# Half of a centring moved from VectorE to ScalarE, and two output blocks gathered in one fp32 product each

## The chip, the cores and the metric

The kernel runs on one core of a Trainium2 chip. The metric is the device time of one execution in microseconds, here the median of three runs. The engines are TensorE (PE in the rows, its weight loads PEld), VectorE (DVE), ScalarE (ACT), GpSimd (POOL) and SyncE (SP), which issues nearly all transfers.

## The reference

A one-layer tower over 2048 token ids from a vocabulary of 128, width 512. Because every token with the same id has the same hidden row, the kernel computes one row for each of the 128 ids and spreads the rows to the tokens at the end.

```python
h = rms_norm(rms_norm(emb_table[ids], norm_weight) @ proj.T)         # token part
h = h + attention(layernorm(h))                                      # q, k, v, softmax, w_out
h = h + moe(layernorm(h))     # 8 experts, top 2, silu(gate) * up, down (512 -> 704 -> 512)
```

## The kernel before

**Layout.** The 128 partitions are the 128 ids. Everything up to the output is a 128 x 512 matrix, worked in column halves of 256 where a step feeds TensorE. Weights arrive as fp32 from HBM. ScalarE writes a rounded part (`hi`, type fp32r) and VectorE the remainder (`lo = raw - hi`), and TensorE forms hi\*hi + hi\*lo + lo\*hi in fp32r in place of one fp32 product. Each engine has its own instruction list, written out by hand; semaphores order the engines against each other, and within an engine the order is that of the code.

**The start (0 to 35 us).** TensorE projects the embeddings into `ps_h[0]` (in `ps_x`) and `ps_h[1]` (in `ps_acc`), L764. VectorE takes the moments (L581, L583), which gives `mean`, and writes `x1 = ps_h - mean`, one half after the other (L586). TensorE turns each half of `x1` as soon as it is there (`turn`, L736, which waits on `x1_ready`), ScalarE rounds the turned half to `x1T_hi` (`turned_hi_half`, L402) and VectorE takes `x1T_lo` (L601). Around these lie ScalarE's roundings of the attention weights (`qkv_hi`, L388, twelve pieces of 512 columns: three before `x1T_hi`, nine behind it) and VectorE's remainders (`qkv_lo`, L576, six of 1024 columns). Then ScalarE scales the value product by `k_x1` (`qkv_scaled`, L392), which needs GpSimd's `scales` (L346). GpSimd's stream between its constants and L346 is empty.

**The middle (35 to 134 us).** Sixteen gate and up units (L883), then eight down units (L915): four for the left 272 output columns, four for the right 240. The left columns' sum ends in `acc[0]`, the right columns' in `acc[1]`.

**The end.** `GATHERS` is the list of 26 gathers: 0 to 15 are the sixteen token blocks of the left columns, 16 to 25 those of the right columns (blocks 0 and 1 alone, then pairs, then 14 and 15 alone). `LEFT` is 16. The left ones are put between the right down units. For the right ones ScalarE rounds `acc[1]` to `row_hi` (L493), VectorE takes `row_lo` (L726), and TensorE multiplies each by a one-hot matrix of the ids (`gather`, L929: hi and lo, fp32r, into one of six banks in turn). ScalarE copies the even gathers out of PSUM (L274), VectorE the odd ones (L276), and SyncE stores each as in `STORES` (L326):

```python
STORES = [[0, 1, 2, 3], [4, 5, 6, 7], [8, 9, 10, 11], [12, 13, 14, 15],
          [16], [17], [18], [19], [20, 21], [22, 23], [24, 25]]
```

`onehot` is declared fp32r and holds 0 and 1. `x1` is read last when `h2_hi` and `h2_lo` are made from it (units 6 and 7), so it is free at the end.

Of the kernel before, what the change touches and what calls it, by code (L numbers as in the profile page):

```python
# [18 lines left out]
F32 = mybir.dt.float32  # L19
# [3 lines left out]
ALU = mybir.AluOpType  # L23
ACT = mybir.ActivationFunctionType
AX = mybir.AxisListType

P = 128
# [9 lines left out]
def tower_program(nc, ids, embT, cols, rows, projT, wqkvT, woT, gate_up, down_left, down_right, out):  # L37
    T = out.shape[0]
    DC = embT.shape[1]
    D = DC * P  # L40
    TB = T // P
    EXPERTS, HALVES, _, _, _, HALF = gate_up.shape
    GATES = EXPERTS * HALVES
    SPP = 2 * HALVES
# [9 lines left out]
    OUT_COLS = [down_left.shape[3], down_right.shape[3]]  # L54
# [12 lines left out]
    with ExitStack() as ctx:  # L67
        def sb(name, shape, dt=F32):
            return ctx.enter_context(nc.sbuf_tensor(name, shape, dt))

        def sem(name):
            return ctx.enter_context(nc.semaphore(name))
# [8 lines left out]
        onehot = sb("onehot", [P, T], F32R)  # L81
# [54 lines left out]
        x1 = sb("x1", [P, D])  # L136
# [11 lines left out]
        x2 = x1  # L148
        inter = qkvT[:, :, :, :].rearrange("p a c v -> p (a c v)")[:, 0:SPP * HALF]

        row_hi, row_lo = (t[:, :, :].rearrange("p c v -> p (c v)") for t in (x2T_hi, x2T_lo))

        def st(i, n=1):
            return stat[:, i:i + n]
# [4 lines left out]
        spare, bn_halves = st(34, 2), st(36, 12)  # L159
        hb_sum, hb_mean, h2_mean, squares, minus_rinv = st(48, 2), st(50), st(52), st(54, 2), st(56)  # L160
        k_scale, k_bias = st(57), st(58, DC)
        mean, var, s_h, k_x1 = mv[:, 0:1], mv[:, 1:2], scales[:, 0:1], scales[:, 1:2]
        logits, expd, routing, top, marked, comb = (router[:, i, :] for i in range(6))

# [15 lines left out]
        ps_h = [ps_x[:, 0:HW], ps_acc[:, 0:HW]]  # L180
# [3 lines left out]
        gather_bank = [ps_gu[:, 0], ps_gu[:, 1], ps_gu[:, 2], ps_gu[:, 3], ps_t[:, 0], ps_t[:, 1]]  # L184
        GATHER_BANKS = len(gather_bank)
        half_cols = [slice(0, HW), slice(HW, D)]
        acc = [ps_acc[:, 0:OUT_COLS[0]], ps_x[:, 0:OUT_COLS[1]]]
# [3 lines left out]
        LEFT = sum(n == 0 for n, _, _ in GATHERS)  # L191
# [21 lines left out]
        embT_squared, sumsq_done, embT_scaled, projected = (  # L213
            sem(n) for n in ("embT_squared", "sumsq_done", "embT_scaled", "projected"))
        moments, c0_ready, scale_step, scales_ready = (
            sem(n) for n in ("moments", "c0_ready", "scale_step", "scales_ready"))
        x1_ready, hb_ready, x1_turned, x1T_hi_ready, x1T_lo_ready = (
            sem(n) for n in ("x1_ready", "hb_ready", "x1_turned", "x1T_hi_ready", "x1T_lo_ready"))
        wqkv_hi_done, wqkv_lo_done = sem("wqkv_hi_done"), sem("wqkv_lo_done")
        gate_split = sem("gate_split")  # L220
        qkv_done, qkv_ready, q_turned, k_turned, v_turned, q_ready, k_ready, v_ready = (
# [13 lines left out]
        hi_done, lo_done, unit_done = sem("hi_done"), sem("lo_done"), sem("unit_done")  # L235
        silu_done, inter_done = sem("silu_done"), sem("inter_done")
        turned, turned_hi, turned_lo = sem("turned"), sem("turned_hi"), sem("turned_lo")
        row_hi_ready, row_lo_ready = sem("row_hi_ready"), sem("row_lo_ready")
        gathered, even_out, odd_out, stored = sem("gathered"), sem("even_out"), sem("odd_out"), sem("stored")

        def hi_count(u, k):
# [24 lines left out]
        def copy_out(eng, i, done):  # L266

            n, j, blocks = GATHERS[i]
            src = gather_bank[i % GATHER_BANKS][:, 0:blocks * OUT_COLS[n]].rearrange("p (j d) -> p j d", j=blocks)
            eng.wait_ge(gathered, i + 1)  # L270
            eng.wait_ge(hi_done, unit_split(UNITS - 3 + 2 * n))
            eng.wait_ge(lo_done, unit_split_lo(UNITS - 3 + 2 * n))
            if done is even_out:
                eng.activation(staged[n][:, j:j + blocks, :], src, ACT.Copy).then_inc(done, 1)  # L274
            else:
                eng.tensor_copy(staged[n][:, j:j + blocks, :], src).then_inc(done, 1)  # L276
# [53 lines left out]
        @block.gpsimd  # L330
        def _(pool):
            pool.memset(ident_b[:], 0.0).then_inc(zeroed, 1)
            pool.memset(ident[:], 0.0).then_inc(zeroed, 1)
            pool.wait_ge(zeroed, 2)

            for square, n in ((ident_b, TB), (ident, P)):
                pool.affine_select(out=square[:], in_=square[:], compare_op=ALU.not_equal, fill=1.0,
                                   base=0, pattern=[[-1, n]], channel_multiplier=1).then_inc(consts, 1)
            pool.iota(row_index[:], [[0, 1]], base=0, channel_multiplier=1,
                      allow_small_or_imprecise_dtypes=True).then_inc(consts, 1)  # L340
            pool.memset(exponent[:], -0.5).then_inc(consts, 1)
            pool.memset(ones[:], 1.0).then_inc(consts, 1)

            pool.wait_ge(scale_step, 3)
            pool.wait_ge(consts, 4)
            pool.tensor_tensor(scales, u2, exponent[:], ALU.pow).then_inc(scales_ready, 1)  # L346

            pool.wait_ge(squared, 2)
            pool.tensor_scalar(u3, squares[:, 0:1], squares[:, 1:2], LN_EPS, ALU.add, ALU.add).then_inc(squared, 1)
            pool.wait_ge(squared, 3)  # L350
            pool.tensor_tensor(k2, u3, exponent[:, 0:1], ALU.pow).then_inc(k2_ready, 1)
# [3 lines left out]
        def _(act):  # L355
# [29 lines left out]
            def qkv_hi(part, landed, chunks):  # L385
                act.wait_ge(landed, 16)
                for c in chunks:
                    act.activation(wqkv_hi[part][:, c], (wv, wq, wk)[part][:, c], ACT.Copy).then_inc(wqkv_hi_done, 1)  # L388
# [7 lines left out]
            act.wait_ge(consts, 2)  # L396
            act.activation(ident_r[:], ident[:], ACT.Copy).then_inc(ident_ready, 1)
            qkv_hi(0, wv_in, range(3))

            def turned_hi_half(dst, n, source, count, ready):  # L400
                act.wait_ge(source, count)
                act.activation(dst[:, 2 * n:2 * n + 2, :], ps_t[:, n, 0:HW].rearrange("p (c v) -> p c v", v=P),  # L402
                               ACT.Copy).then_inc(ready, 1)
# [86 lines left out]
            for i in range(0, LEFT, 2):  # L490
                copy_out(act, i, even_out)
            act.wait_ge(unit_done, UNITS)
            act.activation(row_hi[:, out_cols[1]], acc[1], ACT.Copy).then_inc(row_hi_ready, 1)  # L493
            for i in range(LEFT, len(GATHERS), 2):
                copy_out(act, i, even_out)
# [3 lines left out]
        def _(dve):  # L499
# [82 lines left out]
            dve.wait_ge(moments, 2)  # L582
            dve.bn_aggr(mv, bn_halves).then_inc(moments, 1)  # L583
            dve.wait_ge(moments, 3)
            for n in range(2):
                dve.tensor_scalar(x1[:, half_cols[n]], ps_h[n], mean, None,  # L586
                                  ALU.subtract).then_inc(x1_ready, 1)

            dve.wait_ge(sumsq_done, 1)
            dve.tensor_scalar(c0, sumsq, RMS_EPS / D, RMS_EPS * RMS_EPS, ALU.mult,  # L590
# [142 lines left out]
        def _(pe):  # L733
            def turn(dst, src, done, chunks=DC):
                for c in range(chunks):
                    ins = pe.transpose(dst[:, c * P:(c + 1) * P], src[:, c * P:(c + 1) * P], ident[:])  # L736
                ins.then_inc(done, 1)
# [13 lines left out]
            for j in range(TB):  # L751
                ins = pe.matmul(ps_gu[:, j // 4, (j % 4) * P:(j % 4 + 1) * P],  # L752
                                ident_b[:, j:j + 1].to_broadcast([P, P]), ids_b[:], start=True, stop=True)
# [7 lines left out]
            for n in range(2):  # L761
                pe.wait_ge(proj_in[n], 16)
                for c in range(DC):
                    ins = pe.matmul(ps_h[n], embT_w[:, c], proj_half[n][:, c], start=(c == 0),  # L764
                                    stop=(c == DC - 1))
# [5 lines left out]
            for c in range(DC):  # L771
                ins = pe.matmul(sumsq_wide, embT_sq[:, c], ones[:].to_broadcast([P, P]), start=(c == 0),
                                stop=(c == DC - 1))
            ins.then_inc(sumsq_done, 1)
            keep_busy(3, ps_gu[:, 2], HW)
            for n in range(2):
                pe.wait_ge(x1_ready, n + 1)
                turn(ps_t[:, n], x1[:, half_cols[n]], x1_turned, 2)
            keep_busy(2, ps_gu[:, 2], HW)

# [38 lines left out]
            for c in range(DC):  # L819
                pe.wait_ge(k_ready, c // 2 + 1)  # L820
                ins = pe.matmul(scores, qkvT[:, 1, c], qkvT[:, 2, c], start=False, stop=(c == DC - 1))
# [97 lines left out]

            def gather(i):  # L920
                n, first, blocks = GATHERS[i]
                pe.wait_ge(row_lo_ready, n + 1)
                if i >= GATHER_BANKS:

                    pe.wait_ge(even_out if i % 2 == 0 else odd_out, (i - GATHER_BANKS) // 2 + 1)
                for k in range(blocks):
                    token = (first + k) * P
                    for part in (row_hi, row_lo):
                        ins = pe.matmul(gather_bank[i % GATHER_BANKS][:, k * OUT_COLS[n]:(k + 1) * OUT_COLS[n]], onehot[:, token:token + P],  # L929
                                        part[:, out_cols[n]], start=(part is row_hi), stop=(part is row_lo))  # L930
                ins.then_inc(gathered, 1)
# [15 lines left out]
            for i in range(LEFT, len(GATHERS)):  # L947
                gather(i)
# [48 lines left out]
```

## Time and profile before

| | us |
|---|---|
| median of 3 runs | 144.89 (144.59 to 145.18) |
| profiled execution, its own time | 145.25 |
| its span, first to last instruction | 143.5 |
| PE busy | 135.7 (95%) |
| DVE busy | 120.7 (84%) |
| ACT busy | 105.4 (73%) |
| POOL busy | 3.9 (3%) |

The profiled execution's own time is 1.75 us more than its span (what lies ahead of the first and behind the last instruction). The mean granted TensorE clock is 0.999 of full speed. Times in the rows are microseconds from the span's start. A busy share is an average over stages; what an edit is worth is read where the edit is.

### The profile page before, as it was taken

The numbers are of one execution on the slowest core, as the hardware profiler recorded it, in microseconds if no ns is written. First come the engines' busy times: TensorE is split into PE (matmuls) and PEld (weight loads), VectorE is DVE, ScalarE is ACT, GpSimd is POOL, SyncE is SP. The second block draws the span as 40 slices with busy tenths as digits, with TensorE's granted clock in tenths as the row PEclk, the third lists the DMA queues.
The fourth block names the chain that finished last, engine by engine and source line by source line (L and its number), as shares of the span: only waits on it lengthen the run. The fifth ranks groups of instructions, "written<-read, shape, count | busy, mean of one in ns | idle before, by whom it ended". The sixth has DMA issues, their size and how long they took to land.

```text
span 143.5 us, 2524 instructions
## 1 busy us (share of the span) xinstructions
PE 135.7 (95%) x904; PEld 126.8 (88%) x904; DVE 120.7 (84%) x186; ACT 105.4 (73%) x188; POOL 3.9 (3%) x14
## 2 busy tenths in 40 slices
PE   7999999999999999999999999999999999999750
PEld 2896686779999999999999999999999999999650
DVE  2949996889999999989999999999999999622260
ACT  3237977869999888898987788998997689122340
POOL 2000400003000000000000000000000000000000
PEclk9999999999999999999999999999999999999999
DMA  3998999996869899999999899999989900367096
GB/s 101 409 423 357 360 426 432 414 421 292 301 224 358 339 327 371 314 325 389 330 374 330 325 412 320 330 407 378 373 362 339 408 35 0 116 235 249 25 311 237
DMA packets 9595, 44.76 MB, mean 312 GB/s; under 512 B 864, under 2 KB 4976, under 8 KB 6256
## 3 DMA queue, kind: packets, MB, share of 16 engines
q1 hardware_dynamic: 9440, 44.58, 82.0%
q8 instruction: 7, 0.11, 0.3%
q10 hardware_dynamic: 144, 0.02, 0.1%
q14 instruction: 4, 0.03, 0.1%
HBM read 40.41 MB, written 4.19 MB: 311 GB/s over the span
## 4 chain that ended last, share of the span: by engine, by line
PE 89%; ACT 5%; DVE 2%; issue 1%; DVEq 0%; ACTq 0%
PE ps_gu L883 41%; PE ps_acc L915 12%; PE ps_x L915 10%; PE ps_gu L929 3%; PE ps_t L894 3%; PE ps_gu L852 3%; PE ps_acc L743 3%; PE ps_gu L789 3%; PE ps_t L929 2%; ACT interT_hi L388 2%; ACT slot_hi L388 1%; PE ps_x L764 1%; PE ps_acc L764 1%; PE ps_gu L752 1%; PE ps_t L736 1%; PE ps_gu L809 1%
## 5 line engine op out<-in xcount | busy, mean ns | idle before, releaser
L366 ACT ACTIVATE slot_hi<-raw 128x704 fp32r<-128x704 f32 x64 | 46.8, 788 | 0.0
L883 PE MATMUL ps_gu<-slot_hi,x1T_hi 128*128 128x352 f32 x120 | 39.8, 332 | 0.0
L883 PE MATMUL ps_gu<-slot_hi,x1T_lo 128*128 128x352 f32 x120 | 38.8, 324 | 0.0
L883 PE MATMUL ps_gu<-slot_lo,x1T_hi 128*128 128x352 f32 x120 | 38.8, 323 | 0.0
L518 DVE TENSOR_TENSOR slot_lo<-raw,slot_hi 128x1408 fp32r<-128x1408 f32 x24 | 38.2, 1625 | 0.5 <-ACT slot_hi L366 0.4
L510 DVE TENSOR_TENSOR slot_lo<-raw,slot_hi 128x816 fp32r<-128x816 f32 (+3 forms) x32 | 26.0, 886 | 0.0
L368 ACT ACTIVATE slot_hi<-raw 128x816 fp32r<-128x816 f32 (+3 forms) x32 | 22.8, 783 | 1.8 <-PE ps_acc L915 1.0
L883 PEld LDWEIGHTS ps_gu<-slot_hi,x1T_hi 128*128 128x128 f32 x120 | 22.6, 188 | 0.1
L883 PEld LDWEIGHTS ps_gu<-slot_lo,x1T_hi 128*128 128x128 f32 x120 | 22.6, 188 | 0.0
L883 PEld LDWEIGHTS ps_gu<-slot_hi,x1T_lo 128*128 128x128 f32 x120 | 22.6, 188 | 0.0
L506 DVE TENSOR_TENSOR slot_lo<-raw,slot_hi 128x704 fp32r<-128x704 f32 x16 | 13.7, 884 | 0.2 <-ACT slot_hi L366 0.2
L374 ACT ACTIVATE qkv<-ps_gu,stat 128x352 f32<-128x352 f32 x16 | 8.8, 553 | 6.7 <-PE ps_gu L883 6.7
L915 PE MATMUL ps_acc<-slot_hi,interT_hi 128*128 128x272 f32 x44 | 12.9, 292 | 0.0
L915 PE MATMUL ps_acc<-slot_lo,interT_hi 128*128 128x272 f32 x44 | 12.7, 288 | 0.0
L915 PE MATMUL ps_acc<-slot_hi,interT_lo 128*128 128x272 f32 x44 | 12.6, 287 | 0.0
L915 PE MATMUL ps_x<-slot_lo,interT_hi 128*128 128x240 f32 x44 | 12.1, 276 | 0.0
L915 PE MATMUL ps_x<-slot_hi,interT_hi 128*128 128x240 f32 x44 | 12.1, 275 | 0.0
L915 PE MATMUL ps_x<-slot_hi,interT_lo 128*128 128x240 f32 x44 | 12.1, 275 | 0.0
L532 DVE SCALAR_TENSOR_TENSOR qkvT<-qkv,router,ps_gu 128x352 f32<-128x352 f32 x16 | 9.2, 576 | 0.0
L276 DVE COPY raw<-ps_gu 128x272 f32<-128x272 f32 (+2 forms) x9 | 4.3, 483 | 5.2 <-PE ps_gu L929 5.1
L274 ACT ACTIVATE raw<-ps_gu 128x272 f32<-128x272 f32 (+2 forms) x9 | 3.8, 429 | 6.6 <-PE ps_gu L929 6.4
L915 PEld LDWEIGHTS ps_x<-slot_lo,interT_hi 128*128 128x128 f32 x44 | 8.4, 190 | 0.0
(174 smaller groups left out, 222.9 us busy)
## 6 DMA issues: line engine op xcount, KB each, us to landing
raw<-gate_up SPq DMA_DIRECT2D x15, 1408.0 KB, 8.0
raw<-down_left SPq DMA_DIRECT2D x4, 1496.0 KB, 8.0
raw<-down_right SPq DMA_DIRECT2D x4, 1320.0 KB, 6.7
raw<-wqkvT SPq DMA_DIRECT2D x3, 1024.0 KB, 8.8
out<-raw SPq DMA_DIRECT2D x4, 544.0 KB, 3.2
raw<-gate_up SPq DMA_DIRECT2D x2, 704.0 KB, 10.8
raw<-projT SPq DMA_DIRECT2D x2, 512.0 KB, 4.3
wo<-woT SPq DMA_DIRECT2D x1, 1024.0 KB, 13.9
```

Of the source, the lines that this page charges most:

```text
L366: act.activation(gate_part(slot_hi, u)[:, k, :, 0:HALF], gate_raw(u, k), ACT.Copy).then_inc(hi_done, 1)
L368: act.activation(down_part(slot_hi, u, k), down_raw(u, k), ACT.Copy).then_inc(hi_done, 1)
L374: act.activation(silu[:, u % 2], ps_gu[:, 2 * (u % 2), 0:HALF], ACT.Silu, scale=k2).then_inc(silu_done, 1)
L388: act.activation(wqkv_hi[part][:, c], (wv, wq, wk)[part][:, c], ACT.Copy).then_inc(wqkv_hi_done, 1)
L506: dve.tensor_tensor(gate_part(slot_lo, u)[:, k, :, 0:HALF], gate_raw(u, k), gate_part(slot_hi, u)[:, k, :, 0:HALF].bitcast(F32), ALU.subtr ...
L510: dve.tensor_tensor(down_part(slot_lo, u, k), down_raw(u, k), down_part(slot_hi, u, k).bitcast(F32), ALU.subtract).then_inc(lo_done, 1)
L518: dve.tensor_tensor(slot_lo[:, u % SPLIT, 0:GATE_COLS].rearrange("p (c n) -> p c n", n=HALF + EXPERTS)[:, 2 * k:2 * k + 4, 0:HALF], raw[:, ...
L532: dve.scalar_tensor_tensor(out=inter[:, s * HALF:(s + 1) * HALF], in0=silu[:, u % 2], scalar=comb[:, e:e + 1], in1=ps_gu[:, 2 * (u % 2) + ...
L743: pe.matmul(bank[:, 0:n_cols], zeros[:].to_broadcast([P, P]), zeros[:].to_broadcast([P, n_cols]), start=True, stop=True)
L883: ins = pe.matmul(ps_gu[:, 2 * (u % 2) + g, 0:HALF], x[:, c], w[:, c, g, 0:HALF], start=(c == 0 and n == 0), stop=(c == DC - 1 and n == 2))
L915: ins = pe.matmul(acc[n], x[:, pair * CHUNKS + c], w[:, c], start=False, stop=(last and c == b - 1 and m == 2))
L929: ins = pe.matmul(gather_bank[i % GATHER_BANKS][:, k * OUT_COLS[n]:(k + 1) * OUT_COLS[n]], onehot[:, token:token + P], part[:, out_cols[n] ...
```

## The change

Two edits that have nothing to do with each other.

1. The second half of `x1` is written by ScalarE, as `ps_h[1] + minus_mean`, where VectorE wrote it after the first half. GpSimd makes `minus_mean` (128 x 1) from `mean` as its first instruction after its constants. The two halves get a semaphore each.
2. Behind the last down unit ScalarE first copies `acc[1]` unrounded to `row` (in `x1`'s space) and then rounds it to `row_hi` as before. Gathers 16 and 17 wait for `row` and not for `row_lo`, and are one product each in plain fp32 (`onehot` read as fp32). Gathers 18 to 25 are as before.

```diff
+        row = x1[:, 0:OUT_COLS[1]]
+        minus_mean = st(62)
 POOL
+            pool.wait_ge(moments, 3)
+            pool.tensor_scalar(minus_mean, mean, -1.0, None, ALU.mult).then_inc(mean_negated, 1)
             pool.wait_ge(scale_step, 3)
 ACT
             qkv_hi(0, wv_in, range(3))
+            act.wait_ge(mean_negated, 1)
+            act.wait_ge(projected, 2)
+            act.activation(x1[:, half_cols[1]], ps_h[1], ACT.Identity, bias=minus_mean).then_inc(x1_half_ready[1], 1)
...
             act.wait_ge(unit_done, UNITS)
+            act.activation(row, acc[1], ACT.Copy).then_inc(row_ready, 1)
             act.activation(row_hi[:, out_cols[1]], acc[1], ACT.Copy).then_inc(row_hi_ready, 1)
 DVE
-            for n in range(2):
-                dve.tensor_scalar(x1[:, half_cols[n]], ps_h[n], mean, None,
-                                  ALU.subtract).then_inc(x1_ready, 1)
+            dve.tensor_scalar(x1[:, half_cols[0]], ps_h[0], mean, None,
+                              ALU.subtract).then_inc(x1_half_ready[0], 1)
 PE
             for n in range(2):
-                pe.wait_ge(x1_ready, n + 1)
+                pe.wait_ge(x1_half_ready[n], 1)
                 turn(ps_t[:, n], x1[:, half_cols[n]], x1_turned, 2)
...
             def gather(i):
                 n, first, blocks = GATHERS[i]
-                pe.wait_ge(row_lo_ready, n + 1)
+
+                whole = i in (LEFT, LEFT + 1)
+                if whole:
+                    pe.wait_ge(row_ready, 1)
+                else:
+                    pe.wait_ge(row_lo_ready, n + 1)
...
-                for k in range(blocks):
+                if whole:
+                    ins = pe.matmul(gather_bank[i % GATHER_BANKS][:, 0:OUT_COLS[n]],
+                                    onehot[:, first * P:(first + 1) * P].bitcast(F32), row, start=True, stop=True)
+                for k in range(0 if whole else blocks):
```

ScalarE's instructions at the start, before: three roundings, then the two `x1T_hi` halves (`x1_turned` counts TensorE's turns).

```order
5 L388 ACTIVATE interT_hi<-raw 128x512 [waits wv_in]
6 L388 ACTIVATE interT_hi<-raw 128x512 x2
7 L402 ACTIVATE x1T_hi<-ps_t 128x256 [waits x1_turned] x2
8 L388 ACTIVATE interT_hi<-raw 128x512 [waits wv_in]
9 L388 ACTIVATE interT_hi<-raw 128x512 [waits wq_in]
```

And with the change (the same lines are some five further down in the file; `x` is `x1`, `stat` holds `minus_mean`):

```order
5 L393 ACTIVATE interT_hi<-raw 128x512 [waits wv_in]
6 L393 ACTIVATE interT_hi<-raw 128x512 x2
7 L406 ACTIVATE x<-ps_acc,stat 128x256 [waits projected,mean_negated]
8 L410 ACTIVATE x1T_hi<-ps_t 128x256 [waits x1_turned] x2
9 L393 ACTIVATE interT_hi<-raw 128x512 [waits wv_in]
10 L393 ACTIVATE interT_hi<-raw 128x512 [waits wq_in]
```

The new instruction stands ahead of both `x1T_hi` halves, and waits for GpSimd.

VectorE's instructions at the same place with the change; before, a second `TENSOR_SCALAR x<-ps_acc,stat 128x256` stood behind row 15.

```order
12 L590 BN_STATS stat<-ps_x 128x6 [waits projected]
13 L590 BN_STATS stat<-ps_acc 128x6 [waits projected]
14 L592 BN_AGGR stat<-stat 128x2 [waits moments]
15 L594 TENSOR_SCALAR x<-ps_x,stat 128x256 [waits moments]
16 L598 TENSOR_SCALAR stat<-ps_gu 128x1 [waits sumsq_done]
17 L585 TENSOR_TENSOR interT_lo<-raw,interT_hi 128x1024 [waits wqkv_hi_done]
18 L609 TENSOR_TENSOR x1T_lo<-ps_t,x1T_hi 128x256 [waits x1T_hi_ready] x2
```

The first remainder of the weights (row 17) comes forward by one instruction.

TensorE's instructions behind the last down unit, before (gathers 16, 17 and the first half of 18):

```order
762 L929 MATMUL ps_t<-x1T_hi,onehot 128x240 [waits even_out,row_lo_ready]
763 L929 MATMUL ps_t<-x1T_lo,onehot 128x240
764 L929 MATMUL ps_t<-x1T_hi,onehot 128x240 [waits odd_out,row_lo_ready]
765 L929 MATMUL ps_t<-x1T_lo,onehot 128x240
766 L929 MATMUL ps_gu<-x1T_hi,onehot 128x240 [waits even_out,row_lo_ready]
767 L929 MATMUL ps_gu<-x1T_lo,onehot 128x240
```

And with the change (`x` is `row`, `x1T_hi` and `x1T_lo` hold `row_hi` and `row_lo`):

```order
762 L940 MATMUL ps_t<-x,onehot 128x240 [waits even_out,row_ready]
763 L940 MATMUL ps_t<-x,onehot 128x240 [waits odd_out,row_ready]
764 L945 MATMUL ps_gu<-x1T_hi,onehot 128x240 [waits even_out,row_lo_ready]
765 L945 MATMUL ps_gu<-x1T_lo,onehot 128x240
```

Four fp32r products became two fp32 ones, with an earlier wait; gather 18 is the first that waits for `row_lo`.

## Rows read from the trace of the kernel before

**Rows 1.** The page: the span, and the shares of the chain that ended last

```profile
span 143.5 us, 2524 instructions
...
PE 89%; ACT 5%; DVE 2%; issue 1%; DVEq 0%; ACTq 0%
```

**Rows 2.** The chain that ended last, 10 to 18 us: start, us, what

```profile
10.56 0.22 DVE stat L583
...
10.80 0.50 DVE x L586
...
11.34 0.45 PE ps_t L736 x2
...
11.82 0.38 ACT x1T_hi L402
...
12.21 0.39 ACT x1T_hi L402
...
17.28 0.58 ACT qkv L392
```

**Rows 3.** The timeline, GpSimd and what VectorE did beside it: start, us, engine

```profile
15.39 1.62 POOL L346 TENSOR_TENSOR stat<-stat,exponent 128x2 f32<-128x2 f32 x1 [13.57 <-DVE stat L613]
32.34 0.64 POOL L349 TENSOR_SCALAR stat<-stat 128x1 f32<-128x1 f32 x1 [15.33 <-ACT qkv L450]
33.06 0.57 POOL L351 TENSOR_TENSOR stat<-stat,exponent 128x1 f32<-128x1 f32 x1
15.22 1.22 DVE L576 TENSOR_TENSOR interT_lo<-raw,interT_hi 128x1024 fp32r<-128x1024 f32 x1
31.93 0.88 DVE L506 TENSOR_TENSOR slot_lo<-raw,slot_hi 128x704 fp32r<-128x704 f32 x1
```

**Rows 4.** The timeline, ScalarE, VectorE and TensorE around the second half of x1

```profile
10.45 0.61 ACT L388 ACTIVATE interT_hi<-raw 128x512 fp32r<-128x512 f32 x1
11.20 0.48 DVE L586 TENSOR_SCALAR x<-ps_acc,stat 128x256 f32<-128x256 f32 x1
11.66 1.22 DVE L576 TENSOR_TENSOR interT_lo<-raw,interT_hi 128x1024 fp32r<-128x1024 f32 x1
11.74 0.44 PE L736 MATMUL ps_t<-ident,x 128*128 128x128 f32 x2
```

**Rows 5.** The timeline, the ScalarE instruction most like the new one, and its follower

```profile
26.75 0.47 ACT L431 ACTIVATE vo<-ps_gu,vo 128x256 f32<-128x256 f32 x1
27.12 1.46 ACT L366 ACTIVATE slot_hi<-raw 128x704 fp32r<-128x704 f32 x2
```

**Rows 6.** The chain that ended last: from the last down product to gather 16

```profile
133.68 0.38 ACT x1T_hi L493
...
134.08 0.42 DVE x1T_lo L726
```

**Rows 7.** The timeline, TensorE at gathers 16 to 18, first copy, first stores

```profile
134.54 0.38 PE L929 MATMUL ps_t<-x1T_hi,onehot 128*128 128x240 f32 x1 [0.90 <-DVE x1T_lo L726]
...
135.09 0.28 PE L929 MATMUL ps_gu<-x1T_hi,onehot 128*128 128x240 f32 x1
135.06 0.37 ACT L274 ACTIVATE raw<-ps_t 128x240 f32<-128x240 f32 x1 [1.02 <-PE ps_t L929]
135.46 0.34 SPq L326 DMA_DIRECT2D out<-raw  x1
...
136.33 0.44 SPq L326 DMA_DIRECT2D out<-raw  x1
```

**Rows 8.** The chain: four fp32 products of 256 columns, two records each

```profile
8.33 1.74 PE ps_acc L764 x8
```

**Rows 9.** Stretches at the end: busy time by engine, clock, DMA share, GB/s

```profile
136.60:136.80 0.20, 0.20 (x4) 0.20 (x4) 0.20 (x1) 0.17 (x1) 0.00 (x0) 1.00 0.39 120
...
137.40:137.60 0.20, 0.20 (x4) 0.20 (x4) 0.20 (x1) 0.08 (x1) 0.00 (x0) 1.00 1.03 350
...
142.20:142.40 0.20, 0.00 (x0) 0.00 (x0) 0.00 (x0) 0.00 (x0) 0.00 (x0) 1.00 0.28 87
```

More of the change, by code:

```diff
@@ L216, in tower_program @@
             sem(n) for n in ("moments", "c0_ready", "scale_step", "scales_ready"))
-        x1_ready, hb_ready, x1_turned, x1T_hi_ready, x1T_lo_ready = (
-            sem(n) for n in ("x1_ready", "hb_ready", "x1_turned", "x1T_hi_ready", "x1T_lo_ready"))
+        hb_ready, x1_turned, x1T_hi_ready, x1T_lo_ready = (
+            sem(n) for n in ("hb_ready", "x1_turned", "x1T_hi_ready", "x1T_lo_ready"))
+        x1_half_ready, mean_negated = [sem(f"x1_half_ready{n}") for n in range(2)], sem("mean_negated")
         wqkv_hi_done, wqkv_lo_done = sem("wqkv_hi_done"), sem("wqkv_lo_done")
@@ L237, in tower_program @@
         turned, turned_hi, turned_lo = sem("turned"), sem("turned_hi"), sem("turned_lo")
-        row_hi_ready, row_lo_ready = sem("row_hi_ready"), sem("row_lo_ready")
+        row_hi_ready, row_lo_ready, row_ready = sem("row_hi_ready"), sem("row_lo_ready"), sem("row_ready")
         gathered, even_out, odd_out, stored = sem("gathered"), sem("even_out"), sem("odd_out"), sem("stored")
```

## The prediction, as it was made before the change was run

> **What bounds the kernel now.** I read the page's chain first, then the chain in order of time at the two places where the change works, then the timeline there. The chain of 143.5 us is 89% TensorE, 5% ScalarE and 2% VectorE [rows 1]. So nearly everywhere TensorE is the limit, and what comes late ahead of it moves the end by as much. The change touches two of the few places where TensorE is not.
>
> At the start the chain runs VectorE (moments, first half of `x1` at 10.80), TensorE (turn, 11.34), ScalarE (`x1T_hi` at 11.82 and 12.21, then nine roundings without a gap to 17.28, then the scaled value product) [rows 2]. The second half of `x1` is not in it, but near it: written 11.20 to 11.68, turned 11.74 to 12.18, and ScalarE rounds it at 12.21 [rows 2, 4]. ScalarE is idle from 11.06 to 11.82, where the new instruction is put [rows 2, 4].
>
> At the end the chain is rounding 0.38, remainder 0.42, then gathers from 134.54 [rows 6]. Behind them come the stores: the transfer engines are partly idle (0.39) at 136.60, full (1.03) from 137.40, and done in the slice from 142.20 [rows 9].
>
> **GpSimd's negation.** `mean` is there at 10.78 (10.56 + 0.22) [rows 2]. GpSimd starts about 0.1 after its releaser, as in L346 at 15.39 behind the instruction that row names, so at 10.87. Its duration is the open price. The rows give 0.64 for L349, a one-column `tensor_scalar` as here, 0.57 for L351 (one column, power) and 1.62 for L346 (two columns, power) [rows 3]. These don't fit a cost by columns. They fit a wait. L346 began at 15.39 while VectorE ran a remainder with two SBUF operands, 15.22 to 16.44, and 16.44 + 0.57 is 17.01, exactly where L346 ends. L349 began at 32.34 inside another, 31.93 to 32.81, and ended 0.17 behind it, at 32.98. So I read the plain one-column instruction as about 0.17, and what is more as waiting for VectorE. When the new one starts, VectorE is in L586, which reads PSUM and a pointer scalar: no such wait. I take 0.17, done at 11.04. Bounds: 0.1 below, 0.64 if L349's time was its own.
>
> The Trainium skill, SBUF — State Buffer, section "Who interferes with whom" and the one on the two sides, says that GpSimd shares a port pair with VectorE under an exclusive lock, which a VectorE instruction with two SBUF inputs takes for its whole length. The trace agrees in the two cases above (17.01 and 32.98). By that rule the negation is short if it starts under L586 and very late if VectorE's next remainder gets in first; the second is a rival below. [...]
>
> **ScalarE's half.** The nearest row is L431, Identity with a bias from a pointer, 128 x 256 out of PSUM: 0.47, and its follower starts 0.37 after it [rows 5]. ScalarE has it from 11.08 to 11.55; it is free at 11.06 and has 0.74 until 11.82, so with 0.37 to spend nothing behind it moves. The order of the changed program holds the same two table loads as before. `x1`'s second half is then ready at 11.55, not 11.68. TensorE has the first turn from 11.34; each half is two products, so it can take the second at 11.58, and be done near 12.02 (0.44 as now [rows 4]). ScalarE's second `x1T_hi` started at 12.21 behind a first one that took 0.38 from 11.82 [rows 2]; back to back a ScalarE instruction of this kind starts 0.1 before the end of the one ahead (0.37 against 0.47 [rows 5]). So it can start at 12.11: **gain 0.10**, and no more, since the first half is untouched. The nine roundings follow, then L392, which also needs `scales`: ready at 17.01 now [rows 3], 0.27 before 17.28.
>
> **VectorE's side.** It loses one instruction: L590 and the first remainder (L576, now at 11.66 [rows 4]) come 0.40 earlier (10.80 to 11.20, the step from one `x1` half to the next [rows 2, 4]), the remainder at 11.26. The remainders after it wait for ScalarE's roundings, so most of this is handed to waits. `scales` hangs on this list and comes earlier too, by up to 0.3, never later. It is hidden behind ScalarE: cost and gain nothing. The middle: TensorE's, so the 0.10 is carried to the end.
>
> **The end.** ScalarE's new copy takes the place of the rounding: 133.68 to 134.06 (0.38 [rows 6]; same shape, same source). TensorE starts at 134.06 + 0.04 = 134.10, not 134.54: 0.44 earlier. Now gathers 16 and 17 take 0.55 (134.54 to 135.09, where gather 18 starts [rows 7]), four fp32r products. In fp32 a product of 256 columns is two records of 1.74 / 8 = 0.218 [rows 8], so 0.204 at 240 columns, and two gathers are four records: 0.82, with the 0.11 that the first product after a wait now costs over the others (0.55 - 4 x 0.11) it is 0.93. Gather 18 could start at 135.03 against 135.09. It also needs `row_lo`: rounding from 133.96 to 134.34 or 134.06 to 134.44, remainder 0.42 behind it, so 134.78 to 134.88 with TensorE's wake-up 134.92 at the latest. That is before 135.03, so it isn't what ends last. **Gain 0.06**, taken as 0.05.
>
> Gather 16 itself comes earlier: 134.10 + 0.11 + 0.41 + some 0.2 of flow = 134.8 against 135.06, so its store is issued at about 135.2, not 135.46 [rows 7]. I give this nothing: it carries 120 KB of 1,920, the transfer engines are idle in part until 137.40, and they are full only from the store of gather 18 on (issued at 136.33 [rows 7], data about 1 us later [rows 9]). From 137.40 at 350 GB/s to 142.25 is what is left, and its start moves with gather 18 only.
>
> **Sum.** 145.25 - 0.10 - 0.05 = 145.10 for the profiled execution, whose own time is 0.36 above the median of the runs shown. Against 144.89 it is **144.75**. That is 0.1%; I call no change what is within 0.5% (0.72 us), about what a measurement of this kernel can tell.
>
> **Rivals.**
> - **GpSimd's instruction takes 0.64 by itself** (L349 read as its own time). Done at 11.51, ScalarE 11.55 to 12.02, TensorE's second turn 12.06 to 12.50, second `x1T_hi` at 12.53: 0.32 later than 12.21, and less 0.05 at the end, +0.27: 145.15. For it: L349's row; against it: the two ends that fit the wait. 18%.
> - **GpSimd is locked out (slower).** VectorE's remainder now stands directly behind one `x1` half and L590, at 11.26. If GpSimd hasn't its operand by then, it waits until 12.48 (11.26 + 1.22), is done at 12.65, ScalarE's half ends at 13.17, the turn at 13.65, and the second `x1T_hi` starts at 13.68: +1.47, less 0.05, 146.3. The same comes of a first GpSimd instruction that costs 1.62. It decides from a start 0.4 later than I take. L346's start within 0.1 of its releaser speaks against it. 6%.
> - **The stores are what ends last, from the first on.** Then the 0.26 of gather 16 counts in full, with 0.10 at the start: -0.36, 144.5. For it: the transfer engines are full in the last 4.8 us; against it: the idle share at 136.60. 15%.
> - **The start gains nothing** (the second `x1T_hi` waits for ScalarE, not for the turn), and the end loses the 0.1 that fp32 may take more (0.95 for two gathers and the start): 144.9. Inside the forecast's own spread.
>
> My forecast, 144.75 give or take 0.2, has 57%; the rest, 4%, is what I haven't seen. Range: the cases reach from 144.5 to 145.15, the median of three runs moved by 0.3 either way before, and the locked-out case is left out: **144.1 to 145.5**. Faster by over 0.5% needs twice the third rival's gain: 5%. Slower by over 0.5%: the lock and a part of the unseen, 7%. Within 0.5%: 88%.
>
> **What the changed profile would show.** GpSimd's first `tensor_scalar` at 10.87 for under 0.3; ScalarE's new half at about 11.08; the two `x1T_hi` 0.29 apart; L392's row 0.1 earlier. At the end, TensorE's first gather 0.42 behind the start of ScalarE's copy (now 134.54 - 133.68 = 0.86), gather 18 within 0.1 of the 1.41 (135.09 - 133.68) that it now stands behind it, and the last transfers too. I am wrong if GpSimd's row is over 0.4 (first and second rival), if the first store's lead is still there when the last one lands, or if fp32 records at 240 columns are over 0.23.

## The result: 0.32% slower, and the loss is at the start

| | before | changed |
|---|---|---|
| median of 22 runs each, same chips, us | 145.0 (144.5 to 145.59) | 145.51 (144.79 to 146.38) |
| profiled execution: own time, span, us | 145.25, 143.5 | 145.74, 144.0 |

The ratio of the changed kernel to the one before is 1.0032, with a 95% interval of 1.0018 to 1.0045, so some 0.46 us more. It is within the 0.5% that I call no change, but clear of noise, against the -0.15 us that I had summed, and the median is just above my range. Three executions in the chip's slower state, all in the moved-weight runs below, are left out of every time and ratio. A ratio is not exactly the quotient of the two medians; where they differ in what they say, both are given.

The page of the changed kernel, what answers to [rows 1]:

```profile
span 144.0 us, 2527 instructions
...
PE 82%; ACT 6%; DMA 5%; issue 1%; SPq 1%; DVEq 0%; DVE 0%; ACTq 0%
```

There is a new owner in the chain, a transfer, with 5%. The chain in order of time, changed kernel, 2 to 18 us (start, us, what), answers to [rows 2]:

```profile
2.57 7.58 DMA raw<-wqkvT
...
10.18 0.03 ACT interT_hi L393
...
11.84 0.37 ACT x L406
...
12.26 0.45 PE ps_t L744 x2
...
12.73 0.39 ACT x1T_hi L410
13.12 2.60 ACT interT_hi L393 x5
...
17.81 0.58 ACT qkv L397
```

And the timeline there, ScalarE, then VectorE's mean and GpSimd:

```profile
10.18 1.67 ACT L393 ACTIVATE interT_hi<-raw 128x512 fp32r<-128x512 f32 x3 [5.39 <-DMA raw<-wqkvT]
11.75 0.46 ACT L406 ACTIVATE x<-ps_acc,stat 128x256 f32<-128x256 f32 x1
12.11 0.37 ACT L410 ACTIVATE x1T_hi<-ps_t 128x256 fp32r<-128x256 f32 x1
12.73 0.39 ACT L410 ACTIVATE x1T_hi<-ps_t 128x256 fp32r<-128x256 f32 x1 [0.26 <-PE ps_t L744]
13.02 2.70 ACT L393 ACTIVATE interT_hi<-raw 128x512 fp32r<-128x512 f32 x5
10.22 0.21 DVE L592 BATCH_NORM_AGGREGATE stat<-stat 128x2 f32<-128x12 f32 x1
10.52 0.24 POOL L348 TENSOR_SCALAR stat<-stat 128x1 f32<-128x1 f32 x1 [8.71 <-DVE stat L592]
```

The first attention weight, wv, lands here just before 10.18, when ScalarE starts to round it. In the profile of before that was 9.40 (it is the time at which the three roundings begin that end at 11.06 [rows 4]). The three roundings now end at 11.85, so ScalarE is never idle where the new instruction stands. Its 0.37 is paid, and then `x1T_hi`'s second half waits 0.26 for a turn that has become late: TensorE could not turn what ScalarE had not written. The fourth rounding, which opens the block of nine, starts at 13.02.

At the end the changed kernel gains about what was summed. Timeline, ScalarE, TensorE, SyncE and VectorE behind the last down product, answers to [rows 6, 7]:

```profile
134.23 0.37 ACT L501 ACTIVATE x<-ps_x 128x240 f32<-128x240 f32 x1 [3.55 <-PE ps_x L923]
134.65 1.08 PE L940 MATMUL ps_t<-x,onehot 128*128 128x240 f32 x4 [0.46 <-ACT x L501]
135.39 0.45 PE L945 MATMUL ps_gu<-x1T_hi,onehot 128*128 128x240 f32 x1
135.68 0.27 PE L945 MATMUL ps_gu<-x1T_lo,onehot 128*128 128x240 f32 x1
135.76 0.34 SPq L329 DMA_DIRECT2D out<-raw  x1
...
139.03 0.40 DVE L279 COPY raw<-ps_gu 128x240 f32<-128x240 f32 x1
```

The last copy of before, timeline:

```profile
138.55 0.40 DVE L276 COPY raw<-ps_gu 128x240 f32<-128x240 f32 x1
```

Counted from ScalarE's first instruction behind the down units (134.23, before 133.68 [rows 6]): the first gather stands 0.42 behind it (before 0.86), the first store 1.53 (before 1.78 [rows 7]), the last copy 4.80 (before 138.55 - 133.68 = 4.87). The last transfers are done in this slice:

```profile
142.60:142.80 0.20, 0.00 (x0) 0.00 (x0) 0.00 (x0) 0.00 (x0) 0.00 (x0) 0.50 0.60 197
```

0.60 of the slice is 142.72, 8.49 behind (the 0.50 is the granted clock, and TensorE has nothing left to do there); before, 0.28 of the slice from 142.20 [rows 9] is 142.26, 8.58 behind. The end gained 0.07 to 0.09. Of the loss ahead of it, 134.23 - 133.68 = 0.55, 0.53 was there when the scaled value product starts (17.71, before 17.18). That 0.53 compares two single executions whose weights landed at different times; the steps below take it apart into 0.74 for the edit, less 0.21 by which the second execution would have been ahead without it.

### The profile page after: what moved, and what is told of

It reads as the page before. It is cut to its first block, busy times and chain, and to the rows that moved or that the text cites. A ratio compares the mean times of both kernels' runs of the same rounds, so it can differ in the third digit from the quotient of the medians.

```text
span 144.0 us, 2527 instructions
## 1 busy us (share of the span) xinstructions
PE 135.2 (94%) x904; PEld 126.3 (88%) x904; DVE 120.6 (84%) x185; ACT 105.8 (73%) x190; POOL 4.1 (3%) x15
## 4 chain that ended last, share of the span: by engine, by line
PE 82%; ACT 6%; DMA 5%; issue 1%; SPq 1%; DVEq 0%; DVE 0%; ACTq 0%
PE ps_gu L891 40%; PE ps_acc L923 11%; PE ps_x L923 10%; DMA raw<-wqkvT 5%; PE ps_t L902 3%; PE ps_gu L945 3%; PE ps_gu L860 3%; ACT interT_hi L393 3%; PE ps_gu L797 3%; ACT slot_hi L393 1%; PE ps_t L945 1%; PE ps_t L744 1%; PE ps_gu L817 1%; PE ps_acc L817 1%; PE ps_gu L744 1%
```

## The experiments

**Theories.** A: ScalarE's row is the bound of the start, and its idle time ahead of `x1T_hi` depends on when wv lands against when the mean is there. Where wv lands late, edit 1 costs ScalarE's time and the late turn. B: the loss is in the fp32 gathers or the stores. C: the loss is the way of the half over GpSimd and ScalarE, wherever the weight lands. All ratios are to the kernel before, run on the same chip in the same job.

**Each edit alone.** In the first, `row` is not written and `whole` is always False. The second has only the gather's part of the diff.

```diff
-                whole = i in (LEFT, LEFT + 1)
+                whole = False
```

> Edit 1 alone (ScalarE's half of x1), gathers as before. Theory A: the loss is at the start, because the first attention weight lands late enough that ScalarE has no idle time where the new instruction stands; so it costs its 0.37 and the wait for a later turn: +0.4 to +0.7 us against before, a bit more than both edits together (+0.46). Rival B: the loss is in the fp32 gathers or the stores: then this run is within 0.1 us of before or 0.1 faster.

Measured: 145.67 against 145.22, ratio 1.0032 (1.0010 to 1.0054).

> Edit 2 alone (two fp32 gathers), the start as before. Theory A: -0.05 to -0.1 us against before, as the changed profile showed behind the last down product. Rival B: +0.4 to +0.5 us.

Measured: 145.24 against 145.22, ratio 1.0002 (0.9984 to 1.0020). B falls: the loss comes with edit 1. The 0.07 us that the trace shows at the end is below what five rounds can tell. In edit 1's own profile wv is at 10.46 and the fourth rounding at 13.30, 2.84 later, as in the changed kernel (13.02 - 10.18):

```profile
10.46 1.67 ACT L393 ACTIVATE interT_hi<-raw 128x512 fp32r<-128x512 f32 x3 [5.73 <-DMA raw<-wqkvT]
...
13.02 0.38 ACT L410 ACTIVATE x1T_hi<-ps_t 128x256 fp32r<-128x256 f32 x1 [0.26 <-PE ps_t L743]
13.30 2.70 ACT L393 ACTIVATE interT_hi<-raw 128x512 fp32r<-128x512 f32 x5
```

**Time of ScalarE alone.** The kernel before, with a copy that nobody uses:

```diff
             qkv_hi(0, wv_in, range(3))
+            act.activation(qkv[:, 2, half_cols[0]], wv[:, 0, half_cols[0]], ACT.Copy)
```

> The kernel before, with one ScalarE copy of 128 x 256 (SBUF to SBUF, some 0.3 us from start to start, its result used by nobody) behind the third rounding; VectorE still writes both halves of x1. Theory A: ScalarE has no idle time there in most executions, so the copy alone costs +0.1 to +0.35 us. Rival C: nothing is handed over, so it costs nothing (within 0.05).

Measured: 145.32 against 145.22, ratio 1.0021 (1.0005 to 1.0038). By the ratio that is +0.3 us, from 0.07 to 0.55, and by the medians only +0.10. With nothing handed over, ScalarE's time alone costs something, which C can't say; how much is known only roughly.

```profile
10.27 1.67 ACT L388 ACTIVATE interT_hi<-raw 128x512 fp32r<-128x512 f32 x3 [5.48 <-DMA raw<-wqkvT]
11.85 0.40 ACT L399 ACTIVATE qkv<-raw 128x256 f32<-128x256 f32 x1
12.15 0.64 ACT L403 ACTIVATE x1T_hi<-ps_t 128x256 fp32r<-128x256 f32 x2
12.68 2.71 ACT L388 ACTIVATE interT_hi<-raw 128x512 fp32r<-128x512 f32 x5
```

No idle time stands in any of these rows behind the first: from wv to the fourth rounding it is 2.41.

**The half further ahead.** First behind one rounding, later behind two:

```diff
-            qkv_hi(0, wv_in, range(3))
+            qkv_hi(0, wv_in, range(1))
             act.wait_ge(mean_negated, 1)
             act.wait_ge(projected, 2)
             act.activation(x1[:, half_cols[1]], ps_h[1], ACT.Identity, bias=minus_mean).then_inc(x1_half_ready[1], 1)
+            qkv_hi(0, wv_in, range(1, 3))
```

> Edit 1 alone, but ScalarE's half of x1 stands behind the first of the three roundings and not behind the third. The turn of the second half is then done before ScalarE comes to x1T_hi, so only ScalarE's own time is left. Theory A: where the weight lands late, the wait of 0.26 for the turn is gone and 0.37 is left: 0.2 to 0.35 us faster than the run with edit 1 alone, +0.1 to +0.4 against before. Rival C (the loss is the way over GpSimd to ScalarE): ScalarE then waits for GpSimd with two roundings behind it, so this run is as slow as edit 1 alone or slower.

Measured: 145.62 against 145.22, ratio 1.0038 (1.0023 to 1.0054), no faster than edit 1 alone. That is a miss, and the profile says why:

```profile
9.54 0.63 ACT L393 ACTIVATE interT_hi<-raw 128x512 fp32r<-128x512 f32 x1 [4.55 <-DMA raw<-wqkvT]
10.71 0.47 ACT L406 ACTIVATE x<-ps_acc,stat 128x256 f32<-128x256 f32 x1 [0.53 <-POOL stat L348]
...
12.64 2.71 ACT L393 ACTIVATE interT_hi<-raw 128x512 fp32r<-128x512 f32 x5
```

Now ScalarE waits 0.53 for GpSimd with two roundings behind the waiting instruction. The mean is there at 10.34 and the fourth rounding starts 2.30 behind it. Against the kernel before, an estimate from this row and those of the moved-weight runs below: +0.58 where wv lands early (2.30 - 1.72; with edit 1 it would be -0.07), and some +0.45 where it lands 0.25 ahead of the mean (with edit 1 +0.74). What an early landing had given is lost, part of what a late one cost is saved, and over the landings seen the two cancel. I had written the expectation for the late case alone, the same fault as in the prediction. With two roundings ahead (`range(2)`, `range(2, 3)`):

> Edit 1 alone, with ScalarE's half of x1 behind the second of the three roundings. Theory A, as the traces so far give it: with wv landing 0.25 us ahead of the mean, x1T_hi no longer waits for the turn and 0.37 of the 0.74 us is left; with wv 0.8 us ahead, 0.05 is left, and ScalarE doesn't wait for GpSimd with two roundings behind it. So +0.05 to +0.37 us against before, faster than edit 1 alone by 0.2 to 0.4. Rival C (the way over GpSimd costs by itself): as slow as edit 1 alone, +0.45.

Measured: ratio 0.9997 (0.9981 to 1.0014), that is -0.28 to +0.20 us; by the medians, 145.30 against 145.11, +0.19.

```profile
11.22 0.48 ACT L406 ACTIVATE x<-ps_acc,stat 128x256 f32<-128x256 f32 x1
...
12.64 2.72 ACT L393 ACTIVATE interT_hi<-raw 128x512 fp32r<-128x512 f32 x5
```

No idle time stands in these rows, and the fourth rounding starts 1.79 behind the mean (10.85). Same edit, same route over GpSimd, other place in ScalarE's list, and the loss is gone to within 0.2 us. C's +0.45 falls here too. The expectation's middle (+0.2) is at the interval's edge.

**The weight moved.** wv ahead of projT (and taken out of the loop of loads behind it), so that ScalarE has idle time in every execution:

```diff
+            sp.dma_start(wv, wqkvT[0]).then_inc(wv_in, 16)
             for n in range(2):
                 sp.dma_start(proj_half[n], projT[n]).then_inc(proj_in[n], 16)
...
```

> The kernel before with the first attention weight (wv) loaded ahead of projT, so that it lands some 2.5 us earlier and the projection 2.5 us later; a base for the next run. ScalarE is then idle for some 4 us ahead of x1T_hi in every execution. Some 1.5 to 3 us slower than before.

Measured: 149.11 against 145.0, ratio 1.0285 (1.0251 to 1.0318); I had expected at most 3 us. The mean comes 3.71 later than in the profile of before (14.48 against 10.77), where I had taken 2.5. The projection starts at 8.38 in the chain (before 6.42), and its first half takes 3.53 (before 1.90): TensorE's mean granted clock is 0.66 from 8 to 10 us and 0.50, its lower level of 1.2 GHz, from 10 to 12 us, after an idle stretch from 6 to 8 us; before, it is 1.00 in all of these.

> The same with edit 1 (ScalarE's half of x1). Theory A (the loss is that ScalarE has no idle time at that place): here it has, so edit 1 costs nothing: 0 to -0.1 us against the run with wv first and VectorE's half. Rival C (the way over GpSimd and ScalarE costs by itself): +0.3 to +0.5 us as it does in the kernel as it is.

Measured: 148.75, ratio 1.0210 (1.0155 to 1.0266), from 147.2 to 149.29. The times scatter too much for a tenth, and with them the clock: the two executions under 147.3 have a mean granted clock of 0.992 and 0.993, the other three 0.981 to 0.984. The rows of the start can be compared. VectorE's half first, then ScalarE's, mean at 14.48 and 14.56:

```profile
15.53 0.78 ACT L403 ACTIVATE x1T_hi<-ps_t 128x256 fp32r<-128x256 f32 x2 [6.88 <-PE ps_t L737]
16.20 2.70 ACT L389 ACTIVATE interT_hi<-raw 128x512 fp32r<-128x512 f32 x5
```

```profile
14.93 0.47 ACT L407 ACTIVATE x<-ps_acc,stat 128x256 f32<-128x256 f32 x1 [6.22 <-POOL stat L349]
15.61 0.71 ACT L411 ACTIVATE x1T_hi<-ps_t 128x256 fp32r<-128x256 f32 x2 [0.21 <-PE ps_t L744]
16.21 2.70 ACT L394 ACTIVATE interT_hi<-raw 128x512 fp32r<-128x512 f32 x5
```

From the mean to the fourth rounding it is 1.72 with VectorE's half and 1.65 with ScalarE's: with idle time, edit 1 gains 0.07 in these two profiles, where the prediction had 0.10.

The other way, 264 KB of rows ahead of wv: no idle time in any execution.

> The kernel before with the 264 KB of rows loaded ahead of wv, so that wv lands some 0.6 us later; a base for the next run. ScalarE has no idle time ahead of x1T_hi in any execution. 0.2 to 0.8 us slower than before.

Measured: 146.53, ratio 1.0097 (1.0067 to 1.0126); more than expected.

> The same with edit 1. Theory A: the full price in every execution, ScalarE's 0.37 and the wait of 0.26 for the turn: +0.55 to +0.7 us against the run with wv later and VectorE's half. Rival C: the same +0.3 to +0.5 us as everywhere.

Measured: 147.52, ratio 1.0170 (1.0122 to 1.0218). Between the two medians lies 1.0, above the 0.55 to 0.7 expected. From wv to the fourth rounding the rows give 0.73, VectorE's half first (13.54 - 11.44 = 2.10), then ScalarE's (13.90 - 11.07 = 2.83):

```profile
11.44 1.67 ACT L388 ACTIVATE interT_hi<-raw 128x512 fp32r<-128x512 f32 x3 [6.61 <-DMA raw<-wqkvT]
...
13.54 2.71 ACT L388 ACTIVATE interT_hi<-raw 128x512 fp32r<-128x512 f32 x5
...
18.47 0.67 ACT L392 ACTIVATE qkv<-ps_gu,stat 128x512 f32<-128x512 f32 x1
```

```profile
11.07 1.67 ACT L393 ACTIVATE interT_hi<-raw 128x512 fp32r<-128x512 f32 x3 [6.35 <-DMA raw<-wqkvT]
...
13.62 0.38 ACT L410 ACTIVATE x1T_hi<-ps_t 128x256 fp32r<-128x256 f32 x1 [0.26 <-PE ps_t L743]
13.90 2.70 ACT L393 ACTIVATE interT_hi<-raw 128x512 fp32r<-128x512 f32 x5
...
18.59 0.67 ACT L397 ACTIVATE qkv<-ps_gu,stat 128x512 f32<-128x512 f32 x1
```

The 1.0 of the medians is another thing. At the scaled product the two profiles are only 0.12 apart: wv landed 0.37 earlier in the second, and in the first ScalarE also waited for the third weight (wk, in use from 16.37), so 0.24 of the 0.73 would not have counted there. Another 0.90 comes between the scaled product and the last down product (116.50 and 117.40). There the page of the second shows TensorE's granted clock at 0.5, its lower level of 1.2 GHz, in one of its 40 slices (14.6 to 18.2 us); the first has no such slice:

```profile
PEclk9999599999999999999999999999999999999997
```

TensorE had been busy for 1.88 of the 4 us from 10 to 14 (2.22 in the first). Of the second kernel's five executions the two with a mean clock of 0.990 and 0.991 took 146.84 and 146.83, the three at 0.980 to 0.982 took 147.52 to 148.97. So the times of this pair carry the clock as well, and theory A rests on the rows. That edit 1 brings the lower clock about is not shown.

**The kernel before, twice more,** unchanged, for the landing:

> The kernel before, for one more profile: when wv lands and when the mean is there. Theory A wants it near: less than 0.8 us ahead of the mean in most executions, where the profile shown before had 1.37.

> The same once more: another sample of the time between wv's landing and the mean.

```profile
10.05 1.67 ACT L388 ACTIVATE interT_hi<-raw 128x512 fp32r<-128x512 f32 x3 [5.23 <-DMA raw<-wqkvT]
...
11.63 0.64 ACT L402 ACTIVATE x1T_hi<-ps_t 128x256 fp32r<-128x256 f32 x2
12.16 2.71 ACT L388 ACTIVATE interT_hi<-raw 128x512 fp32r<-128x512 f32 x5
10.08 0.21 DVE L583 BATCH_NORM_AGGREGATE stat<-stat 128x2 f32<-128x12 f32 x1
```

In the first (rows above) wv leads the mean (10.29) by 0.24, and ScalarE has no idle time from 10.05 to the fourth rounding; in the second by 0.54. Behind the fourth rounding the first has a second arrival in ScalarE's row, the third weight:

```profile
15.22 2.20 ACT L388 ACTIVATE slot_hi<-raw 128x512 fp32r<-128x512 f32 x4 [0.35 <-DMA raw<-wqkvT]
```

In that execution edit 1 would have cost some 0.4 and not 0.74 at the scaled product, since 0.35 of it would have been waiting anyway.

**A version that is faster.** If ScalarE's row is the bound, take work from it. Edit 2, VectorE writes both halves of `x1` as before, and VectorE also makes the last of the twelve roundings:

```diff
-            qkv_hi(2, wk_in, range(DC))
+            qkv_hi(2, wk_in, range(DC - 1))
...
                 qkv_lo(part, 0)
+                if part == 2:
+                    dve.wait_ge(wk_in, 16)
+                    dve.wait_ge(wqkv_hi_done, 3 * DC - 1)
+                    dve.tensor_copy(wqkv_hi[2][:, DC - 1], wk[:, DC - 1]).then_inc(wqkv_hi_done, 1)
                 qkv_lo(part, 2)
```

> Edit 2 alone, and the last of the twelve roundings of the attention weights (128 x 512) by VectorE in place of ScalarE, which is what the start waits for in theory A. ScalarE's row is 0.52 shorter; the scaled value product then waits for GpSimd's scales, so 0.1 to 0.4 of it counts: -0.2 to -0.4 us against before, unless a late transfer in the middle gives it back. Rival: ScalarE's row is not what the start waits for: within 0.1 of before.

Measured: 144.86 against 145.11, ratio 0.9972 (0.9952 to 0.9992): faster than before by 0.25 (medians) to 0.41 us (ratio), and than the changed kernel, whose ratio was 1.0032. Edit 2 alone had 1.0002, so what gains is the moved rounding, though the two intervals just overlap.

```profile
15.00 1.68 ACT L389 ACTIVATE slot_hi<-raw 128x512 fp32r<-128x512 f32 x3
16.73 0.69 ACT L393 ACTIVATE qkv<-ps_gu,stat 128x512 f32<-128x512 f32 x1
15.08 1.62 POOL L347 TENSOR_TENSOR stat<-stat,exponent 128x2 f32<-128x2 f32 x1 [13.26 <-DVE stat L615]
```

The scaled product starts at 16.73, 0.03 behind GpSimd's end at 16.70, where before it started at 17.18 in the timeline (17.28 in the chain, [rows 2]), behind ScalarE's last rounding. So for this instruction GpSimd is the next bound. With wv at 10.09 in this profile, the kernel before would have started it at about 16.88 (10.09 + 2.10, and 4.69 from the fourth rounding to the scaled product as in the profile of before): the rows show 0.15 gained. In this execution, the slowest of its twelve, it doesn't reach the end. The chain that ended last runs through another load, that of woT:

```profile
4.68 15.39 DMA wo<-woT
```

It lands at 20.07, and ScalarE's next product on the chain (`qkv` 128 x 256, at 23.14) starts 6.41 behind the scaled product, where it was 5.63 before (17.18 to 22.81). So the gain is shown by the twelve executions, and no profile shows where all of it comes from.

## Why the prediction was wrong, by its steps

**The failed step** is the sentence "it is free at 11.06 and has 0.74 until 11.82, so with 0.37 to spend nothing behind it moves". It is true of the execution that I read, and I took it for a property of the kernel. The idle time is the difference of two arrivals, the mean (projT's transfer and TensorE) and wv (another transfer), and these move against each other. In the changed profile there was no idle time: the instruction cost its 0.37, the late turn another 0.26, and 0.1 of overlap was lost. The fourth rounding's start fits two lines, in all seven profiles of kernels with the old order of loads and either the old list or edit 1's list ahead of that rounding:

- before (also with edit 2 alone, the faster version and the two repeats): the later of wv + 2.10 and mean + 1.72;
- edit 1 (alone and in the changed kernel): the later of wv + 2.84 and mean + 1.65.

The four numbers come from the moved-weight runs above (2.83 there for the 2.84); they give 12.49 for the profile of before (10.77 + 1.72; there the second `x1T_hi` ends at 12.60 [rows 2], and a ScalarE instruction starts 0.1 ahead of its predecessor's end [rows 5]), 12.15 for the repeated one (12.16), and 13.02 for the changed one (13.02). With the changed profile's landings the first line gives 12.28, so the edit's price there is 0.74, and 12.49 - 12.28 = 0.21 is what the two executions differ by without it.

How far wv leads the mean in the ten profiles with that order of loads:

| lead of wv, us | profiles | price of edit 1 by the two lines, us |
|---|---|---|
| 1.37 | 1 (the one I predicted from) | -0.07 |
| 0.75 to 0.80 | 3 | +0.32 to +0.37 |
| 0.54 | 1 | +0.58 |
| 0.22 to 0.25 | 5 | +0.74 |

The mean of the prices is +0.52. Less the 0.07 of the end that is +0.45, and measured is 0.0032 x 145 = 0.46. That they agree to 0.01 is luck: ten landings give such a mean to some 0.2, and in the first repeat the third weight would have taken 0.35 off. My own profile was the one of ten in which the edit is free.

**The steps that held.** GpSimd's negation took 0.24 (0.17 taken; 0.64 was the first rival, which falls). It began 0.09 behind the mean. ScalarE's half took 0.46 and its follower came 0.36 later. The gain with idle time, 0.10, is 0.07 in the runs with wv first. From the scaled product on, the middle carries the shift: from its row's start to ScalarE's first instruction behind the down units it is 116.50 before (17.18 to 133.68) and 116.52 changed (17.71 to 134.23). The end: first gather at +0.42 as computed; the two fp32 gathers take 1.08 from the first start to the last end, where the four fp32r products took 0.71 in the chain of before, 0.37 more (0.38 summed); gain 0.07 against 0.05 taken; the first store's lead of 0.25 shrank to 0.09 at the last transfer, so the third rival, that the stores end last from the first on, falls. One sign named there did not come: gather 18 stands 1.16 behind (135.39), not within 0.1 of 1.41. Its second product, at 1.45 where it was 1.53 (135.21 - 133.68), is the one that follows the end's gain of 0.08.

**A side step that failed without effect** is that `scales` comes "never later". Between the first repeat and the changed kernel, with the same landings, GpSimd's power begins 4.99 and 5.50 behind wv: VectorE's list waits for the late `x1T_hi` too. Its end, 17.31, is still ahead of the scaled product at 17.71.

**The lock-out rival** did not come: the negation started 0.06 behind VectorE's first half (10.52 and 10.46), which reads PSUM. The wait itself fits as I read it. In the changed trace the next GpSimd instruction, the power, began at 15.68 beside a remainder from 15.51 of 1.21, and 16.72 + 0.57 is 17.29, where it ended at 17.31. And a one-column `tensor_scalar` took 0.24 beside an instruction that reads PSUM, and 0.64 beside a remainder [rows 3]. This agrees with the Trainium skill, SBUF — State Buffer, "Who interferes with whom". It is not proof for the power: in all fourteen profiles it starts about 0.17 behind a remainder's start and takes 1.62 or 1.63, so a cost of its own of 1.62 isn't excluded.

**What stays open.** Why wv leads by 0.25 in one execution and by 1.37 in another: the loads were issued at the same times (wv's at 2.57), and nothing in the rows that I read separates them. And whether edit 2 is worth its 0.07 in the time; no run could tell.

## What to carry to other kernels

Where an engine starts its work at a transfer's landing and then waits for another engine, the idle time between is the difference of two arrivals. Before spending it, take several executions, or compute the price at both ends of the landing; one profile is a sample. The median of the runs was known from three, the idle time from one. And where an instruction is added to the engine that feeds the chain, write the chain as the later of two sums (from the transfer, from compute) and ask from which lead on the added time counts: here below 1.1 us.

## What the runs showed that I had not expected

- The landing of the same 1 MB, issued at 2.57 in each, moved between 9.40 and 10.46 among ten profiles, and its lead over the mean by 1.15 us. That is more than twice the change measured here.
- A late transfer can also hit the middle. With edit 2 alone the start was the second earliest (scaled product at 16.81), but a load of the right down units was late, and 117.38 in place of 116.5 passed to the end. In the chain of that profile:

```profile
106.53 10.00 DMA raw<-down_right
116.55 0.81 ACT slot_hi L369
```

  In the faster version's profile the same stretch is 117.28, there by woT's load at 20.07. So in two of the ten profiles more than a faster start had gained was given back to a late load.
- GpSimd's power of two columns takes 1.62 here, of which 1.05 would be, by the reading above, waiting for VectorE's remainder to end. In the faster version the scaled product starts right behind it. Moving it out of a remainder's way was not tried.
